# Spreading the output gates over partitions by DMA, with the softmax divisor spread by transposes

### Which function is being tuned?

```python
D, H, P, E, K = (256, 16, 64, 8, 2)     # width, heads, head size, experts, chosen

def _gate(x, Wsel):
    s = jax.nn.sigmoid(jnp.einsum('bsd,hed->bhse', x, Wsel))
    _, idx = jax.lax.top_k(s, K)
    mask = jax.nn.one_hot(idx, E, dtype=s.dtype).sum(-2)
    return s * mask

def _moe_attn(x, Wq, Wk, Wv, Wo, Wsel_v, Wsel_o):
    q = _rope(jnp.einsum('bsd,hdp->bhsp', x, Wq))
    k = _rope(jnp.einsum('bsd,hdp->bhsp', x, Wk))
    gv = _gate(x, Wsel_v)
    v = jnp.einsum('bsd,bhse,hedp->bhsp', x, gv, Wv)
    att = jax.nn.softmax(jnp.einsum('bhsp,bhtp->bhst', q, k) / np.sqrt(P), axis=-1)
    o = jnp.einsum('bhst,bhtp->bhsp', att, v)
    go = _gate(x, Wsel_o)
    return jnp.einsum('bhsp,bhse,hepd->bsd', o, go, Wo)
```

### Which lines change?

The gates of the outputs are no longer multiplied by the divisor. They are transposed on TensorE right after the first two score tiles of a turn (`turn_gates`), copied to SBUF, stored in DRAM as 16 rows of 512, and read back by four DMAs that repeat each row over 64 partitions (`widen`): 2 MB a turn, half of it into the buffer of `ogT_low`. The divisor is widened to 64 columns a head by a copy, transposed on TensorE (`turn_shares`), and multiplied into the attention's result once (`scale_parts`). `gate_outputs` multiplies that by the rows from DRAM, the second head's into PSUM banks 0, 1, 3 and 2. The first two value tiles of the next turn, and their gating on VectorE, move to this turn, ahead of the projection (at a pair's start they stand by themselves). `rank_two` goes ahead of GpSimd's `low_outputs`, and the third maximum right behind the second gate product. The table of the 0/1 matrix goes away.

```diff
+            def widen(it):
+                sp.wait_ge(gT_done, it + 1)
+                sp.wait_ge(wide_loaded, CREDIT + it * 64)
+                sp.sem_inc(held, 1)
+                sp.dma_start(d["gates"].rearrange("h e s -> (h e) s"), gT[:, :]).then_inc(gT_stored, 16)
+                sp.wait_ge(gT_stored, CREDIT + it * 16 + 16)
+                sp.wait_ge(out_psum, CREDIT + it * KD)
+                sp.sem_inc(held, 1)
+                for half in range(2):
+                    for h in range(2):
+                        rows = d["gates"][h, half * EP:(half + 1) * EP, :].rearrange("e s -> (e s)").partition_broadcast(HP)
+                        sp.dma_start(wide[half][h * HP:(h + 1) * HP].rearrange("p e s -> p (e s)"), rows).then_inc(wide_loaded, 16)
...
 GpSimd, batch():
                 low_x(it + 1)
                 if coming:
                     rank_one(it + 1, ahead)
+                    rank_two(it + 1, ahead)
                 for e in range(EP):
                     low_outputs(it, e)
-                if coming:
-                    rank_two(it + 1, ahead)
...
 TensorE:
             def turn_gates(it):
-                pe.wait_ge(gate_step, CREDIT + it * GATE + GATE)
+                pe.wait_ge(gates_done, it + 1)
+                pe.wait_ge(acc_done, CREDIT + it)
                 for t in range(TT):
-                    mm = pe.transpose(ps[:, GT_BANK, t * P:(t + 1) * P], out_gate[:, t, :], ident[:, :])
+                    mm = pe.transpose(ps[0:2 * E, GT_BANK, t * P:(t + 1) * P], gates[:, t, 2 * E:4 * E], ident[:, :])
                 mm.then_inc(gT_psum, 1)
+            def turn_shares(it):
+                pe.wait_ge(share_done, it + 1)
+                for t in range(TT):
+                    mm = pe.transpose(ps[:, SHARE_BANK, t * P:(t + 1) * P], share_wide[:, t, :], ident[:, :])
+                mm.then_inc(share_psum, 1)
...
             def batch(it, j, b, more, more_pairs):
-                pe.wait_ge(w_low["wv"], j * 2 + 2)
-                values(it, 0, 0)
-                values(it, 0, 1)
                 scores(it, 0)
                 scores(it, 1)
+                turn_gates(it)
                 values(it, 0, 2)
...
-                turn_gates(it)
                 for c in range(TT):
                     attend(it, 1, c)
-                spread_gates(it, 0)
-                spread_gates(it, 1)
+                turn_shares(it)
                 if more or more_pairs:
                     if more_pairs:
                         pe.wait_ge(w_low["wqk"], j + 2)
                     project_raw(it + 1, 0)
-                spread_gates(it, 2)
-                if more or more_pairs:
                     project_raw(it + 1, 1)
-                spread_gates(it, 3)
+                if more:
+                    pe.wait_ge(oT_done, it * 2 + 1)
+                    values(it + 1, 0, 0)
+                    pe.wait_ge(oT_done, it * 2 + 2)
+                    values(it + 1, 0, 1)
                 for n in range(N):
                     project(it, j, n)
...
 VectorE:
+            def scale_parts(it):
+                dve.wait_ge(oT_done, it * 2 + 2)
+                dve.wait_ge(share_psum, it + 1)
+                dve.tensor_tensor(ps[:, SCALED_BANK, :], oT[:, :], ps[:, SHARE_BANK, :], ALU.mult).then_inc(scaled, 1)
...
             def batch(it, j, b, more, more_pairs):
-                gate_values(it, j, b, 0)
...
-                output_gates(it)
+                shares(it)
                 if more or more_pairs:
                     tops(*coming, 0)
-                add_parts(it, 0)
                 for n in range(TT, N):
                     low_probabilities(it, n)
-                low_gates(it)
+                add_parts(it, 0)
                 add_parts(it, 1)
+                if more or more_pairs:
+                    tops(*coming, 1)
+                scale_parts(it)
                 gate_outputs(it, 0)
                 gate_outputs(it, 1)
                 if more or more_pairs:
-                    tops(*coming, 1)
-                gate_outputs(it, 2)
-                gate_outputs(it, 3)
-                if more or more_pairs:
+                    tops(*coming, 2)
                     turn_raw(it + 1)
-                low_outputs(it, 0)
+                gate_outputs(it, 2, more or more_pairs)
                 if more or more_pairs:
                     swap_halves(it + 1)
+                low_outputs(it, 0)
+                gate_outputs(it, 3)
                 low_outputs(it, 1)
                 if more:
-                    tops(*coming, 2)
+                    tops(*coming, 3)
+                low_outputs(it, 2)
                 if more or more_pairs:
                     rotate(it + 1)
-                low_outputs(it, 2)
                 low_outputs(it, 3)
+                if more or more_pairs:
+                    low_qk(it + 1)
                 if more_pairs:
-                    tops(*coming, 2)
-                    low_qk(it + 1)
                     tops(*coming, 3)
-                elif more:
-                    tops(*coming, 3)
-                    low_qk(it + 1)
+                if more:
+                    gate_values(it + 1, j, b + 1, 0)
                 dve.wait_ge(acc_loaded, 16)
```

More of the change, by code:

```diff
@@ L947, in stage_b @@
         cos, sin = sb("cos", [P, 2, S]), sb("sin", [P, 2, S])
-        spread = sb("spread", [P, BLOCKS, P], F32R)
         xT_in = sb("xT", [P, KD, S])
@@ L962, in stage_b @@
         share = sb("share", [P, 2, TT])
-        out_gate = sb("out_gate", [P, TT, P])
-        gT = sb("gT", [P, S], F32R)
+        share_wide = sb("share_wide", [P, TT, P])
+        gT = sb("gT", [2 * E, S])
+        wide_high = sb("wide_high", [P, EP, S])
         prob = [sb(f"prob{h}", [P, TT, S]) for h in range(2)]
@@ L971, in stage_b @@
         ogT = parts("ogT", [P, EP, S])
-        consts_loaded, consts_done, zero_done = sem("consts_b_loaded"), sem("consts_b_done"), sem("zero_done")
+        wide = (ogT[1][:, :, :].bitcast(F32), wide_high[:, :, :])
+        share_step, gT_stored, wide_loaded = sem("share_step"), sem("gT_stored"), sem("wide_loaded")
         tables_loaded, scores_loaded, acc_loaded = sem("tables_loaded"), sem("scores_loaded"), sem("acc_loaded")
@@ L983, in stage_b @@
         pT_psum, pT_high, pT_low, pv_psum = sem("pT_psum"), sem("pT_high"), sem("pT_low"), sem("pv_psum")
-        gate_step, gT_psum, gT_high, gT_low = sem("gate_step"), sem("gT_psum"), sem("gT_high"), sem("gT_low")
-        part_moved, oT_done, spread_psum, og_done = sem("part_moved"), sem("oT_done"), sem("spread_psum"), sem("og_done")
+        share_done, share_psum, gT_psum, gT_done = sem("share_done"), sem("share_psum"), sem("gT_psum"), sem("gT_done")
+        part_moved, oT_done, scaled, og_done = sem("part_moved"), sem("oT_done"), sem("scaled"), sem("og_done")
         oT_high, oT_low0, oT_low1 = sem("oT_high_done"), sem("oT_low0_done"), sem("oT_low1_done")
@@ L990, in stage_b @@
         VSUM = 2 * 2 * 3
-        GATE = 3
         TOPS, RANK = 4, 13
@@ L995, in stage_b @@
         PAIR_BANK = (4, 6, 4, 6)
-        SPREAD_BANK = (6, 2, 4, 2)
+        GATED, GATED_BANK = 5, (0, 1, 3, 2)
+        SHARE_BANK, SCALED_BANK = 3, 2
         ATTEND_BANK = (4, 5)
-        GT_BANK = 6
+        GT_BANK = 7
         HALVES = list(range(NROT // 2, NROT)) + list(range(NROT // 2))
@@ L1008, in _ @@
         def _(sp):
-            for s in (v_psum, s_psum, out_psum, acc_done, vsum_done, og_done, xT_low, gate_step, top_done, rank_step):
+            for s in (v_psum, s_psum, out_psum, acc_done, vsum_done, scaled, wide_loaded, gT_stored, xT_low, top_done, rank_step):
                 sp.sem_inc(s, CREDIT)
@@ L1018, in load_xT @@
                 sp.dma_start(xT_in[:, :, :].unsqueeze(1), d["xT"][bass.ds(b, 1)].rearrange("b p k s -> p b k s")).then_inc(xT_loaded, 16)
+            def widen(it):
[10 more added lines that the diff above has]
+                        sp.dma_start(wide[half][h * HP:(h + 1) * HP].rearrange("p e s -> p (e s)"), rows).then_inc(wide_loaded, 16)
             def pair(j, more):
+                sp.wait_ge(xT_low, CREDIT + j * NB + 1)
+                load_xT(1)
+                widen(j * NB)
                 if more:
@@ L1024, in pair @@
                     load_weights(j + 1)
-                with sp.Fori(0, NB - 1) as b:
-                    sp.wait_ge(xT_low, CREDIT + j * NB + b + 1)
-                    load_xT(b + 1)
+                with sp.Fori(0, NB - 2) as r:
+                    sp.wait_ge(xT_low, CREDIT + j * NB + r + 2)
+                    load_xT(r + 2)
+                    widen(j * NB + r + 1)
+                sp.wait_ge(xT_low, CREDIT + j * NB + NB)
+                load_xT(0)
                 if more:
@@ L1031, in pair @@
                     load_scores(j + 1)
-                sp.wait_ge(xT_low, CREDIT + j * NB + NB)
-                load_xT(0)
+                widen(j * NB + (NB - 1))
             def load_scores(j):
```

(92 more changed lines are left out.)

### Where does the old version spend its time?

How to read it: one execution, slowest core, us unless ns; L and a number is a source line. 1 busy time by engine, 2 the same in 40 slices (tenths; PEclk the granted TensorE clock), 3 DMA queues, 4 the chain that set the end, 5 groups by cost and what they waited for, 6 DMA issues and landing times. The chain is left out here.

```text
span 3977.8 us, 54813 instructions
## 1 busy us (share of the span) xinstructions
PE 3700.6 (93%) x16048; PEld 2538.6 (64%) x16048; DVE 3210.1 (81%) x3580; ACT 2052.2 (52%) x3796; POOL 2709.7 (68%) x2853
## 2 busy tenths in 40 slices
PE   6999999998579999999999999999999999999797
PEld 3444444443357777777777777777777777777686
DVE  6999989999558787877788787878787778878697
ACT  5666666666334454444454545445444445454555
POOL 4887878777556676676667667667667666766434
PEclk9999999999889999999999999999999999999898
DMA  2110111101130010001001001001000000000011
GB/s 77 54 63 13 68 64 70 43 32 59 37 127 16 11 45 11 16 16 39 11 16 40 13 11 41 16 11 45 11 16 18 37 11 21 11 15 11 34 32 48
DMA packets 53670, 131.97 MB, mean 33 GB/s; under 512 B 4222, under 2 KB 33790, under 8 KB 47072
## 3 DMA queue, kind: packets, MB, share of 16 engines
q1 hardware_dynamic: 52560, 127.02, 8.9%
q0 software_dynamic: 1040, 4.19, 0.3%
HBM read 114.16 MB, written 17.04 MB: 33 GB/s over the span
## 5 line engine op out<-in xcount | busy, mean ns | idle before, releaser
L384 POOL TENSOR_TENSOR state<-state,c_rows 128x1024 f32<-128x1024 f32 x256 | 604.1, 2363 | 215.9 <-DVE state L848 213.6
L1358 ACT ACTIVATE prob<-ps_b,negmax 128x512 f32<-128x512 f32 x512 | 346.2, 687 | 659.8 <-DVE negmax L1477 659.8
L848 DVE TENSOR_TENSOR_SCAN state<-dA,ps_a 128x1024 f32<-128x1024 f32 x256 | 585.1, 2286 | 46.0 <-PE ps_a L524 21.2
L1471 DVE TENSOR_TENSOR vg<-ps_b,gates 128x1024 f32<-128x1024 f32 x256 | 313.5, 1224 | 252.3 <-PE ps_b L1196 237.5
L1085 POOL TENSOR_TENSOR qk_full<-vg 128x512 f32<-128x512 f32 x256 | 329.4, 1287 | 253.3 <-DVE vg L1471 253.3
L715 ACT ACTIVATE dA<-dt,a_neg 128x511 f32<-128x511 f32 x512 | 338.4, 712 | 311.6 <-DVE state L848 309.8
L524 PE MATMUL ps_a<-state,ident 128*128 128x512 f32 x1024 | 481.9, 593 | 0.4 <-POOL state L384 0.4
L1098 POOL TENSOR_TENSOR ogT_low<-prob,ogT_high 128x512 fp32r<-128x512 f32 x256 | 324.0, 1299 | 208.6 <-ACT ogT_high L1391 208.6
L1194 PE MATMUL ps_b<-wv_high,xT_high 128*128 128x512 f32 x1024 | 414.9, 405 | 8.9 <-DVE vg L1471 6.7
L1194 PE MATMUL ps_b<-ogT_high,wo_high 128*128 128x512 f32 x1024 | 412.5, 403 | 11.1 <-DVE ogT_low L1523 10.9
L1196 PE MATMUL ps_b<-ogT_high,wo_low 128*128 128x512 f32 x1024 | 404.3, 395 | 0.0
(11 more groups left out here) (246 smaller groups left out, 8625.7 us busy)
## 6 DMA issues: line engine op xcount, KB each, us to landing
xT<-xT_scratch SPq DMA_DIRECT2D x65, 512.0 KB, 3.3
c_rows<-c_scratch SPq DMA_DIRECT2D x32, 1024.0 KB, 5.5
wv<-in_wv SPq DMA_DIRECT2D x8, 1024.0 KB, 4.8
wo<-in_wo SPq DMA_DIRECT2D x8, 1024.0 KB, 6.9
x_in<-in_x SPq DMA_DIRECT2D x8, 512.0 KB, 5.2
x_a<-in_x SPq DMA_DIRECT2D x8, 512.0 KB, 7.4
x_scratch<-x_a SPq DMA_DIRECT2D x8, 512.0 KB, 2.8
xT_scratch<-x2T SPq DMA_DIRECT2D x8, 512.0 KB, 2.7
```

Of the source, the lines that this page charges most:

```text
L384: pool.tensor_tensor(state, state, c_rows[:, n, :].unsqueeze(1).to_broadcast([P, HALF, S]), ALU.mult).then_inc(hc_done, 1)
L848: dve.tensor_tensor_scan(h[s % RING][:, :, :].rearrange("p c s -> p (c s)"), dA[s % RING][:, :, :].rearrange("p c s -> p (c s)"), ps[:, DB ...
L1358: act.activation(prob[h][:, t, :], ps[:, score_bank(t) + h, :], ACT.Exp, bias=negmax[:, t, h:h + 1], accum_out=total[:, h, t:t + 1]).then_ ...
```

### What were the times without the change?

| | |
|---|---|
| median of 3 runs | 3983.34 us (3981.24 to 3987.8) |
| the profiled execution | 3979.61 us, span 3977.8 us |
| busy, share of the span | PE 93%, VectorE 81%, GpSimd 68%, ScalarE 52% |
| busy in 2000 to 2700 us (all in stage B) | PE 689.5, VectorE 561.2, GpSimd 489.2, ScalarE 335.2 us |
| granted TensorE clock there | 1.00 |
| moved by DMA there | 21 GB/s, engines busy 6% |

### Faster or slower?

Run time went down by 1.7%.

The changed kernel takes 3915.0 us (3914.3 to 3919.9, 4 runs) against 3985.6 us for the kernel before beside it: ratio 0.983, 95% interval 0.9815 to 0.9844. Forecast were 3913 us, 3865 to 3970.

What follows compares the result with a forecast made beforehand. The prediction took the kernel as bound in the attention stage by TensorE. It summed 56 x 1.3 us gained and 8 x 0.5 us lost to about 70 us, giving 3913 us, range 3865 to 3970 us.

Steps and rivals of the forecast that it cites:

- TensorE bounds the attention stage: Attention stage: TensorE is busy nearly all the time between 2000 and 2700 us; 64 batches take 2541 us.
- The 1.9 us and the 0.48 us wait ahead of the products: TensorE, per batch: eight spread products of about 0.24 us issue and the wait for the low gates leave.
- The sum: Whole kernel: 56 x 1.3 us gained, 8 x 0.5 us lost, about 70 us in all.
- a net of near 1.9 us: TensorE, per batch: 1.9 + 0.5 - 0.45 us, in the best case 105 to 120 us over 64 batches.
- 0.3 to 0.5 us lost: Each batch: about no waits but no slack either in VectorE's layout, so 0.3 to 0.5 us taken as lost.
- the strongest other side: VectorE's chain of about 17 us has 2 us more hand-offs per batch; kernel near 4015 us; slower given 0.09.
- the first outputs are ready 4.4 us after the last part is added: Way to the projection: first outputs ready just as TensorE comes from the next raw products and two value products.
- the accumulation comes just as the gate transposes want its bank: VectorE's accumulation, which before waited 1.04 us idle, is done just as the moved gate transposes want its bank.
- 1.3 us gained in 56 turns: Turns other than the eight ends of a pair: each gains 1.3 us.
- The pair's end: Eight ends: no value products fill the wait, TensorE stands some 2.5 us; batch gains nothing or loses 1 us.
- the spread gates come in time: DRAM path: 2 MB have nearly 20 us from transposes to use; 1 MB of broadcast rows lands in 5.5 us.

### Why the time came out as forecast, and which steps missed

The main cause: eight spread products, 1.9 us of issue a turn, are off TensorE, and two value tiles (12 products, 2.7 us) stand in the place between the attend products and the projection, where TensorE would otherwise wait. The removal pays only with the values in that place. In the kernel before, with four of the eight products left out it took 3987.6 us against 3985.4 (ratio 1.0006), and with all eight left out 4042.2 us, 59 us more. The first low outputs, which the projection needs, are made by a chain over ScalarE, VectorE and GpSimd, and TensorE waited 2.1 us for it instead. With the values put back to the start of their own turn the changed kernel took 4100.7 us. With products and values both moved, the turns in the middle of a pair of heads fell from 39.95 to 39.00 us, 46 us in 48 turns, and with eight idle products put back they rose to 39.85 us. That run took 3958.9 us, still 27 us under the kernel before: this part of the gain does not hang on the products and comes mostly from the pairs' ends, where waits of the kernel before are gone.

Point by point:

- That TensorE bounds the attention stage, and that the gain is what leaves TensorE, with the value tiles in the way to the projection: right for the changed layout, where eight products put back cost 0.85 us a middle turn (3958.9 against 3915.0 us). The 1.9 us and the 0.48 us wait ahead of the products are no gain by themselves. In the kernel before both lay under the chain to the first low outputs, ready at 2007.99 us, with the projection at 2008.11.
- The sum does not follow from its terms: a net of near 1.9 us less 0.3 to 0.5 us lost is 1.4 to 1.6 us a turn, and 1.3 was used; with 1.5 the forecast would have been 3903 us. Nor do 0.4 us more in each of 64 turns give the 4015 us of the strongest other side; they give 4009.
- That the first outputs are ready 4.4 us after the last part is added, just as TensorE comes from the value products: right. It was 4.5 us (2014.23 to 2018.73 us), and the projection starts about 0.3 us late.
- That the accumulation comes just as the gate transposes want its bank, with 0.3 to 0.5 us a turn lost in all: the term was mis-sized. The wait for the accumulation alone is 0.54 us, and counted from start to start of TensorE's products the two new waits cost 0.89 us. What was missed is GpSimd's last product of the ranking, 1.53 us in the changed kernel and 0.46 in the kernel before. VectorE's first gating waits for it, and the accumulation stands behind. With the accumulation put ahead of that gating the wait is gone and the kernel took 3885.1 us.
- 1.3 us gained in 56 turns, 73 us: it was 0.95 us in the 48 middle turns, 46 us. The others of the 56 are the first turns of a pair, and seven of them were measured 1.32 us longer each, as they hold two value tiles more than in the kernel before.
- The pair's end, where it forecast no gain or a loss of 1 us: wrong in sign. TensorE does stand there for the first outputs, 2.8 us in seven of eight pairs where 2.5 was forecast, and this wait fills the place of the value tiles. But the last turn of a pair is 3.08 us shorter (39.51 against 42.59). In the kernel before it was 2.6 us over the middle turns, with a wait of 1.55 us for VectorE's low outputs and the accumulation 1.2 us late; both are gone, and the forecast had neither. With the first turns' loss of 9 us that leaves 15 us gained at the pairs' ends where 4 us of loss were forecast.
- The start of the stage, 5.4 us earlier, had no term, and its cause was not followed up. That 3915.0 us came out at the 3913 of the forecast is luck in part: a gain put too high in the turns is made up by one left out at the pairs' ends and the start.
- That the spread gates come in time: right. They are issued near 2035.7 us, land within 6 to 10 us, and are used near 2054.4 us.
- The strongest other side, about 4015 us if VectorE's hand-offs took 2 us more a turn: the danger was real. With the third and fourth maxima at their old places, behind the second low output and at the end of the low outputs, VectorE waited 2.3 us for the gates and the kernel took 4034.2 us. The forecast had no term for the clock. A wait of TensorE of about 2 us or more can bring the granted clock down to its lower level, 1.2 GHz, for 3.4 us, which makes a middle turn another 1.5 us longer; in the changed kernel it fell so at the ends of five of the eight pairs, where the turn took 39.6 to 40.4 us instead of 38.9.

### What carries over to other kernels?

Before work is taken off the busiest engine, ask what it would wait for in its place: find the operation that releases its next step, and the time at which that is done. Here the two were 0.1 us apart, the removal was worth nothing alone, and later work had to be moved into the hole. When operations that wait on different engines stand in one queue, put first the one whose result the busiest engine waits for, even if its own input comes a little later. Here two neighbouring steps of VectorE swapped were worth 30 us of 3915.

### What did the runs show of the hardware?

- A wait of 2 us in an otherwise busy TensorE can cost more than itself. In the kernel with all eight products left out, TensorE waited 2.0 to 2.1 us for the first outputs in 62 of 63 turns, and behind 44 of these waits the granted clock fell for 3.4 us; a middle turn with a fall took 41.5 us, one without 39.9. With the values put back late it fell behind 47 of 62 waits of 2.8 to 2.9 us, with the third and fourth maxima late behind 10 of 56 waits of 2.2 to 2.3 us, and in the changed kernel behind four of seven waits of 2.8 us. With half of the products left out the waits for the first outputs were up to 0.4 us, and it fell behind none of them; nor did it in the kernel before behind seven waits of 1.5 us. Why one wait is followed by a fall and the next of the same length is not, no run here settles.
- GpSimd's product of two 128 x 128 tiles took 1.52 to 1.54 us in the 56 turns of the changed kernel in which VectorE ran `qk_low` beside it, an operation whose operands all lie in SBUF, and 0.46 us in the other eight. With the third and fourth maxima late it starts behind the end of `qk_low`, and took 0.46 us in all 64; there the comparison `far`, which now runs beside `qk_low`, took 1.3 us instead of 0.4. The page "GPSIMD Engine Reference" of the Trainium skill (section 8, Key points) says that GpSimd shares its SBUF interfaces with VectorE and meets contention from VectorE's instructions with two SBUF inputs; these durations agree with it.
